# A two-layer cross-attention kernel: other orders of work in the early steps and at the end, other PSUM banks for turned scores

**Profile.** One profiled execution on the slowest core, in us unless ns is written; L12 is line 12 of the kernel. 1 busy time (PEld: TensorE's weight loads), 2 busy tenths in 40 slices (PEclk: granted clock), 3 DMA queues, 4 the chain that ended last, 5 costly groups with the idle time before them and its releaser, 6 DMA issues.

```text
span 223.5 us, 7319 instructions
## 1 busy us (share of the span) xinstructions
PE 213.1 (95%) x2348; PEld 163.5 (73%) x2348; DVE 175.5 (79%) x1301; ACT 143.2 (64%) x312; POOL 179.8 (80%) x232
## 2 busy tenths in 40 slices
PE   7979998999999999999999999999999999999991
PEld 7646765887787777877788778887777777777760
DVE  3699798978788786885877856776779898989962
ACT  3577566675785768655675567757665657574753
POOL 7797799897979979897796768756977979697951
PEclk9999999999999999999999999999999999999998
DMA  5505163000000000000000000000000100000002
GB/s 182 196 13 155 33 203 121 5 1 26 0 3 25 3 23 6 0 26 0 16 12 3 24 4 1 26 3 23 5 28 0 50 4 24 26 25 28 23 4 94
DMA packets 7814, 8.09 MB, mean 36 GB/s; under 512 B 1632, under 2 KB 7136, under 8 KB 7776
## 3 DMA queue, kind: packets, MB, share of 16 engines
q1 hardware_dynamic: 7488, 7.35, 10.3%
q10 hardware_dynamic: 288, 0.27, 0.4%
HBM read 4.60 MB, written 1.05 MB: 25 GB/s over the span
## 4 chain that ended last, share of the span: by engine, by line
PE 83%; POOL 4%; DVE 4%; DMA 2%; ACT 2%; issue 2%; SPq 1%; POOLq 0%; ACTq 0%
PE E L313 16%; PE S L264 14%; PE O L290 13%; PE D L448 6%; PE D L313 5%; PE S L313 3%; PE D L388 3%; PE D L431 3%; PE D L440 3%; PE D L389 3%; POOL t_sb L1203 3%; PE D L411 2%; PE O L485 1%; PE O L484 1%; PE D L362 1%
## 5 line engine op out<-in xcount | busy, mean ns | idle before, releaser
L1203 POOL TENSOR_TENSOR t_sb<-t_sb,mx 128x512 f32<-128x512 f32 x128 | 130.2, 1041 | 27.7 <-DVE t_sb L912 16.0
L674 ACT ACTIVATE p_sb<-E 128x512 f32<-128x512 f32 x80 | 47.8, 597 | 43.5 <-PE E L313 42.8
L912 DVE TENSOR_SCALAR_CACHE_REDUCE t_sb<-S 128x128 f32<-128x128 f32 x256 | 55.8, 286 | 15.6 <-PE S L264 15.6
L910 DVE CUSTOM_DVE_ANT_0 t_sb<-S,mb 128x128 f32<-128x128 f32 x256 | 56.2, 284 | 7.7 <-PE S L264 7.7
L313 PE MATMUL E<-ident,t_sb 128*128 128x128 f32 x320 | 49.8, 278 | 1.4 <-ACT q_sb L740 1.1
L313 PEld LDWEIGHTS E<-ident,t_sb 128*128 128x128 f32 x320 | 35.5, 141 | 21.1 <-POOL t_sb L1203 14.4
L264 PE MATMUL S<-kbd,q_sb 32*128 32x512 f32 x256 | 36.5, 639 | 0.5 <-ACT q_sb L740 0.4
L290 PE MATMUL O<-p_sb,v_aug 128*32 128x128 f32 x960 | 32.4, 276 | 0.0
L290 PEld LDWEIGHTS O<-p_sb,v_aug 128*32 128x32 f32 x960 | 24.4, 109 | 6.1 <-issue 5.2
L674 ACT ACTIVATE p_sb<-D 128x512 f32<-128x512 f32 x31 | 18.5, 598 | 5.2 <-PE D L313 5.1
L910 DVE DVE_READ_ACCUMULATOR2_ANT mx<- 128x1 f32 x256 | 21.4, 83 | 0.0
(11 more groups left out here) (160 smaller groups left out, 343.9 us busy)
## 6 DMA issues: line engine op xcount, KB each, us to landing
kbd<-k_sb SPq DMA_DIRECT2D x60, 32.0 KB, 1.8
x_all<-in_x SPq DMA_DIRECT2D x8, 128.0 KB, 3.6
m_all<-in_mask SPq DMA_DIRECT2D x8, 128.0 KB, 3.8
cT<-in_ctxT SPq DMA_DIRECT2D x2, 512.0 KB, 4.9
out_dram<-y_out SPq DMA_DIRECT2D x7, 128.0 KB, 1.9
wT<-in_w SPq DMA_DIRECT2D x1, 512.0 KB, 4.7
rep<-in_rows ACTq DMA_DIRECT2D x1, 256.0 KB, 4.2
wT<-in_w SPq DMA_DIRECT2D x1, 256.0 KB, 4.5
```

The costliest lines, as they stand in the source:

```text
L674: A(p_sb[:, u % RP], turn_bank(n, r)[:], ACT.Exp).then_inc(s_exp, 1)
L910: last = V.tensor_tensor_reduce(t, s, mb[:, n % RM], 1.0, -3.4e38, ALU.add, ALU.max, top)
L912: last = V.tensor_scalar(t, s, 1.0, None, ALU.mult, ALU.max, accum_out=top)
L1203: G_.tensor_tensor(t, t, mx[:, u % RT].unsqueeze(2).to_broadcast([128, UH, S]), ALU.subtract).then_inc(s_sub, 1)
```

**Timings so far.**

- median of 3 runs: 225.01 us (224.85 to 225.13)
- the profiled execution: 225.3 us, span 223.5 us
- TensorE busy: 213.1 us (95%)
- VectorE busy: 175.5 us (79%)
- GpSimd busy: 179.8 us (80%), 130.2 us of it in 128 subtractions
- ScalarE busy: 143.2 us (64%)
- granted TensorE clock: 0.996

**Computes.**

```python
# layer 0: masked self-attention, gated memory, feed-forward of 512
t = layer_norm(x, g1, be1)
q, k, v = heads(t @ Wq.T + bq), heads(t @ Wk.T + bk), heads(t @ Wv.T + bv)
p = softmax(q @ k.T / sqrt(8) + (1 - mask) * -1e9)
x = x + (p @ v) @ Wo.T + bo + (ctx @ Wg.T + bg)
x = x + relu(layer_norm(x, g2, be2) @ W1.T + b1) @ W2.T + b2
# layer 1: queries from x, keys and values from ctx, no mask
o = softmax(q1(x) @ k1(ctx).T / sqrt(8)) @ v1(ctx)
out = layer_norm(o @ W_o.T + b_o + x, gamma, beta)
```

**Modification.** Unit 1 is turned into bank S1 instead of S0, and unit 3 into S0 instead of E, in the middle steps. In steps 2 and 4 the turn of `xn` and the projection `qk` come earlier; in step 4 `turn(4,1)` and the second norm of group 0 go to step 5, which gets an order of its own on TensorE and ScalarE. GpSimd's `mask_bias`, `biased_x3` and inverse roots stand at other places, `biased_x3` in even steps ahead of `subtract(n, 3)`. Late norms are turned in the free half of bank O instead of D0, which drops waits on `s_y`. The outputs have a ring of four buffers instead of two. At the end, the norms of groups 11 and 12 are turned later, that of 12 has a tile `xn12`, `norm_13` goes before `normalise(30)`, and `shift_14` into `stats_last`. ScalarE's functions follow TensorE's orders. The diff without them and without the ring of outputs:

```diff
@@ -154,19 +154,21 @@
...
         RAMP = 4
-        in_d1 = lambda n, r: n < RAMP or late(n if r == 1 else n + 1)
+        in_d1 = lambda n, r: n < RAMP + (r == 1) or late(n if r == 1 else n + 1)
...
             if r == 1:
-                return D_ps[1] if in_d1(n, 1) else S_ps[0]
-            return D_ps[1] if r == 3 and in_d1(n, 3) else E_ps
+                return D_ps[1] if in_d1(n, 1) else S_ps[1]
+            if r == 3:
+                return D_ps[1] if in_d1(n, 3) else S_ps[0]
+            return E_ps
...
-        SUM_IN_D0 = NORM_IN_D0 = NG0 + 1
+        SUM_IN_D0 = NORM_IN_O = NG0 + 1
         sum_at = lambda G: O_ps[:, TG:2 * TG] if G < NG0 else (S_ps[2] if G == NG - 2 else D_ps[0] if G >= SUM_IN_D0 else D_ps[1])[:, 0:TG]
-        norm_at = lambda G: (O_ps if G in (NG - 4, NG - 2) else D_ps[0])[:, TG:2 * TG] if G >= NORM_IN_D0 else D_ps[1][:, 0:TG]
+        norm_at = lambda G: D_ps[1][:, 0:TG] if G <= NG0 else (O_ps if G <= NG - 5 or G == NG - 3 else D_ps[0])[:, TG:2 * TG]
         norm_b_of = lambda G: norm_b_tiles[G] if G in norm_b_tiles else (stats_b, mv_b, ve_b, rstd_b, nmr_b)
...
@@ -296,11 +300,11 @@
...
                 if r == 0 and n > 0:
-                    pe.wait_ge(s_exp, UN * n - 1 if in_d1(n - 1, 3) else UN * n)
+                    pe.wait_ge(s_exp, UN * n - 1)
                 if r == 0 and n == 0:
...
                 if r == 3 and n == LATE - 1:
-                    pe.wait_ge(s_y, NORM_IN_D0 - NG0)
+                    pe.wait_ge(s_y, 1)
                 if r == 1 and n == 0:
...
@@ -308,7 +312,10 @@
...
                 if r == 3:
-                    pe.wait_ge(s_exp, UN * n + (2 if in_d1(n, 3) else 3))
+                    if in_d1(n, 3):
+                        pe.wait_ge(s_exp, UN * n + 2)
+                    else:
+                        pe.wait_ge(s_max, UN * (n + 1) + 1)
                 for i in range(UH):
...
@@ -338,28 +345,25 @@
...
                 if G == 0:
-                    pe.wait_ge(s_exp, UN * RAMP)
+                    pe.wait_ge(s_exp, UN * RAMP + 2)
                 elif first_layer(G + 3):
                     pe.wait_ge(s_tT, G + 4)
-                if G == NG - 3:
+                if G == NG - 4:
+                    pe.wait_ge(s_xn12, 1)
+                elif G == NG - 3:
                     pe.wait_ge(s_xn13, 1)
...
-                    pe.wait_ge(s_xn2, G + 1 - (G > NG - 3))
-                if NORM_IN_D0 <= G < NG - 4:
-                    pe.wait_ge(s_x2, G + 2)
-                    if any_group(G + 5):
-                        pe.wait_ge(s_q, G + 5)
-                    if G == NG - 5:
-                        pe.wait_ge(s_stb, NG - 2)
+                    pe.wait_ge(s_xn2, G + 1 - 2 * (G > NG - 3))
+                if G == NG - 5:
+                    pe.wait_ge(s_aTt, turned_by_dve(LAST - 2))
                 elif G == NG - 4:
-                    pe.wait_ge(s_aTt, turned_by_dve(LAST - 2))
+                    pe.wait_ge(s_xn13, 1)
                 elif G >= NG - 3:
-                    pe.wait_ge(s_y, (NG - 5 if G == NG - 3 else NG - 4) - NG0 + 1)
+                    pe.wait_ge(s_y, G - 2 - NG0 + 1)
                 for b in range(2):
-                    last = transpose(norm_at(G)[:, half(b)], (xn13 if G == NG - 3 else xn2)[:, half(b)], ident[:])
+                    last = transpose(norm_at(G)[:, half(b)], (xn12 if G == NG - 4 else xn13 if G == NG - 3 else xn2)[:, half(b)], ident[:])
                 last.then_inc(s_R2, 1)
...
@@ -457,10 +461,6 @@
...
                         pe.wait_ge(s_x2, G)
-                        if G == NG - 3:
-                            pe.wait_ge(s_y, G - 3 - NG0 + 1)
-                        elif G - 2 >= NORM_IN_D0:
-                            pe.wait_ge(s_y, G - 2 - NG0 + 1)
                     else:
...
@@ -550,13 +552,25 @@
...
                 else:
-                    turn_xn(m + 1)
+                    qk(m + 1)
                     turn(n - 1, 3)
-                    qk(m + 1)
                 turn(n, 0)
-                if n == RAMP:
-                    turn(n, 1)
-                    turn_xn2(0)
+                values(n - 1)
+            def first_early_step(n):
+                m = n // 2
+                scores(n)
+                turn(n - 1, 1)
+                turn(n - 1, 2)
+                v_project(m)
+                attn_out(m - 1)
+                turn_xn2(m - 2)
+                turn(n - 1, 3)
+                turn(n, 0)
+                hidden_a(m - 2)
+                turn(n, 1)
+                hidden_b(m - 2)
                 values(n - 1)
...
@@ -605,17 +619,14 @@
...
                 turn(n - 1, 3)
-                if n == LAST:
-                    turn_xn2(m - 4)
                 values(n - 2)
...
                     turn(n, 0)
-                    attn_out(NG - 2)
+                    values(n - 1)
                     turn(n, 1)
-                    values(n - 1)
                     return
                 if odd:
-                    if NORM_IN_D0 <= m - 4:
+                    if NORM_IN_O <= m - 4:
                         turn_xn2(m - 4)
...
@@ -633,24 +644,28 @@
...
                     ramp_step(n)
+                elif n == RAMP + 1:
+                    first_early_step(n)
                 elif n < LATE:
...
             turn(LAST, 2)
+            attn_out(NG - 2)
             of_29 = sum_at(NG - 2)[:, half(1)]
...
             values(LAST, (0,))
+            values(LAST, (1,))
             o_back(LAST - 1)
-            values(LAST, (1,))
+            turn_xn2(NG - 5)
+            turn_xn2(NG - 4)
             attn_out_30()
...
             residual(last_sum(1), LAST_G - NG0, 1)
-            turn_xn2(NG - 4)
             turn_xn2(NG - 3)
...
@@ -1018,6 +1045,9 @@
...
                     last = V.bn_stats(stats[:, b], last_sum(b))
+                    if b == 0:
+                        shift_14()
                 last.then_inc(s_stb, 1)
...
@@ -1094,16 +1124,14 @@
...
                     sum_x2(0)
-                elif n == RAMP:
-                    norm_shift_b(0)
                 scores_max(n, 2)
                 scores_max(n, 3)
-                if odd:
-                    norm_shift_a(m + 2)
-                if n == 3:
+                if n <= 2:
+                    norm_shift_a(n + 1)
+                if n == 2:
+                    stats_of_x(4)
+                elif n == RAMP:
                     stats_of_x2(0)
-                elif n == RAMP:
-                    stats_of_x(4)
...
@@ -1131,6 +1159,8 @@
...
                     turn_and_normalise(n - 2)
+                if n == RAMP + 1:
+                    norm_shift_b(0)
                 scores_max(n, 0)
...
@@ -1178,11 +1208,10 @@
...
             turn_and_normalise(LAST - 2)
+            norm_13()
             normalise(LAST - 1)
-            norm_13()
             stats_of_x2(NG - 2)
             turn_and_normalise(LAST)
-            shift_14()
             stats_last()
...
@@ -1281,43 +1309,51 @@
...
                 m = n // 2
-                if any_group(m - 2):
+                if n == 2:
+                    rstd_of_a(3)
+                elif n == RAMP:
+                    mask_bias(n + 1)
+                elif any_group(m - 2):
                     rstd_of_b(m - 2)
...
                 subtract(n, 2)
+                if n > RAMP:
+                    if first_layer(m - 1):
+                        biased_x(m - 1)
+                    if first_layer(m - 3):
+                        biased_x3(m - 3)
+                    if n + 1 < NB:
+                        mask_bias(n + 1)
+                subtract(n, 3)
+                if n <= RAMP:
+                    if n == RAMP:
+                        rstd_of_b(0)
+                    biased_x(m - 1)
+            def odd_step(n):
+                m = n // 2
                 if RM <= n + 1 < NB:
                     mask_bias(n + 1)
-                subtract(n, 3)
-                if first_layer(m - 1):
-                    biased_x(m - 1)
-            def odd_step(n):
-                m = n // 2
                 if first_layer(m - 2):
                     biased_x2(m - 2)
-                if first_layer(m - 3):
-                    biased_x3(m - 3)
                 subtract(n, 0)
                 subtract(n, 1)
-                if first_layer(m + 2) and n > 1:
+                if first_layer(m + 2) and n > 3:
                     rstd_of_a(m + 2)
                 subtract(n, 2)
-                if RM <= n + 1 < NB:
-                    mask_bias(n + 1)
                 subtract(n, 3)
...
                 m, odd = divmod(n, 2)
-                if odd and NORM_IN_D0 <= m - 3 < NG - 4:
+                if odd and NORM_IN_O <= m - 3 < NG - 4:
                     rstd_of_b(m - 3)
...
                     subtract(n, r)
-                if odd and first_layer(m - 3):
-                    biased_x3(m - 3)
```

More of the change, by code:

```diff
@@ L26 @@
 NT, OW, VW = NH // 2, HD + 1, 32
-RT, RP, RV = 6, 12, 3
+RT, RP, RV, RY = 6, 12, 3, 4
```

(80 more changed lines are left out.)

**Forecast.** The prediction took TensorE to bound the kernel almost everywhere the change acts. Its sum was 225.0 - 1.4 (early steps) - 0.7 (xn13 at the end) - 0.5 (late norms) = 222.4 us, range 219.6 to 225.4 us.

**Outcome.** The kernel now needs 1.3% less time.

The changed kernel takes 221.85 us (221.84 to 222.32, 4 runs), beside 225.04 us of the kernel before on the same chip. The ratio is 0.9865, 95% interval 0.9847 to 0.9882: faster by 1.35%. The profiled execution took 221.84 us, its span is 220.0 us, before 225.3 and 223.5.

The account below looks back on a forecast made before the run.

Parts of the forecast that it names:

- The middle steps: Scores of batch 6 to 22: other banks for units 1 and 3 and other GpSimd orders bring 0 us.
- the chain is nearly all TensorE: Scores of batch 6 to 22: 112.8 us, 7.05 us per step, nearly all TensorE work that the change keeps.
- The early steps: Steps 2 to 4: idle time won by moving roots and work, together 1.4 us.
- The term for step 4: Step 4: the root of group 0's second norm, ahead of two GpSimd subtractions, goes behind all four; 0.71 us won.
- The mis-sized term: Steps 2 and 3: the same 0.71 us won again, as an estimate.
- the work moved to step 5: Step 5: turn(4,1) and the second norm cost TensorE the same there, so only idle time is won.
- The end: Before the reciprocal of batch 30: VectorE does xn13 inside its 1.6 us of idle time; 0.7 us won.
- Late norms without waits: Late steps: turns of late norms lose their waits; 0.5 us, an estimate shared with turns leaving the last step.
- The prediction's other half: Last step: turns of late norms leave it; part of the 0.5 us estimate.
- The way to the other side: 16 middle steps: VectorE late by 0.3 us each brings 4.8 us back, 227.2 us; slower by over 0.2% had chance 0.18.

**Why the prediction was right, and where it was wrong.**

The prediction gave 222.4 us by removed waits at both ends; measured were 221.85 us against 225.04 before. The direction and the total held, but the largest single piece of the gain was not in the sum. The pieces that were in it measured 2.05 us where 2.6 were forecast, and the middle gave 1.22 where 0 was; that the total came so near is in part luck.

- **The middle steps, counted as 0 us: wrong.** The step that failed was to take "the chain is nearly all TensorE" for "TensorE has no waiting there". From the scores of batch 6 to those of batch 20 the kernel went from 101.42 to 100.20 us, 1.22 us. This is the main cause of the measured outcome, and it needs two parts of the change together. With the old banks and all else changed the stretch took 101.32 us; with the new banks and GpSimd's sums where they stood, 101.06 us (in two kernels, one built from each side); with both, 100.20 us. The mechanism: turn(n,0) shared bank E with turn(n-1,3), so its weight load had to wait for ScalarE's exponential of that unit. In all 14 steps the load started 0.11 us behind the exponential's end, and in step 11 the turn came 0.95 us behind hidden_a instead of 0.87. With that gone, turn(n,1) of an odd step met a subtraction that three sums of 0.7 us held up (it started 0.53 us behind turn(n,0) instead of 0.43), and only with two of these sums moved to another place, ahead of the last subtraction of the even step, did both waits go. The kernel with only the banks put back took 223.16 us, 1.3 us more than the changed one.
- **The early steps, 1.4 us: right in cause for step 4, too large for steps 2 and 3.** Measured were 1.04 us from scores(2) to scores(6), and 0.93 by putting these steps back on all engines. The term for step 4 was 0.71 us, the root on GpSimd ahead of subtractions that TensorE waits for: steps 4 and 5 gained 0.76 us together, and putting back only VectorE's and GpSimd's orders (norms, roots and masks together) cost 0.76 us over steps 2 to 5. The mis-sized term is the same 0.71 us again for steps 2 and 3, an estimate: they gained 0.28 us, and not by a root, as with VectorE and GpSimd put back they still took 10.83 us, against 11.27 before. That the work moved to step 5 costs TensorE there what it cost before left out a new wait: scores(5) starts 2.62 us sooner, but the next step is 1.50 us longer, 0.63 us of that a wait for GpSimd, whose root, sums and mask now stand in a row. Taking one mask out of that row (0.30 us, 0.50 with the gaps around it) made that step 0.51 us shorter.
- **The end, 0.7 us for xn13: right, and 0.53 us in size.** With norm_13 alone put back behind the reciprocal of batch 30, the stretch from scores(31) to the end took 16.88 us, as before (16.91), instead of 16.38. The last 0.2 us do not come through because TensorE is next in line: it reaches its matmul of batch 31 (L499) at 214.04 us, and VectorE has had the data ready since 213.45 + 0.31 = 213.76.
- **Late norms without waits, 0.5 us as an estimate: 0.48 us in the trace**, as 0.45 and 0.46 us won in steps 27 and 29 and 0.43 given back in step 30 to a wait for GpSimd. The prediction's other half, that turns leave the last step, earned nothing that shows: with norm_13 alone put back the end took its old time. That the wait went is read from the two traces, and why is open: the norm moved to another bank, and ScalarE now writes it out ahead of its copy of the values (v_aug), so that it is done 0.56 us before TensorE's attn_out starts. The old wait guarded the left half of bank D0 against a reader of its right half. The Trainium skill, "PSUM — Partial Sum Buffer", section "PSUM bank collisions raise a hardware error", states that two engines may not access one bank and quadrant at once, not even in disjoint columns. No run here shows a collision; the traces show a wait on that guard that made a step 0.45 us longer.
- **The way to the other side, VectorE's maximum or biased_x3 late by 0.3 us in each middle step, 227.2 us: did not come.** In step 11 of the changed kernel VectorE has done the first unit's maxima by 82.1 us, and TensorE turns unit 3 of step 10 into S0 at 82.83. Even steps take 7.07 us with biased_x3 in them and, in the kernel with GpSimd's sums where they stood, 7.07 without.

**What to carry to other kernels.**

When TensorE is shown as busy throughout, compare the distance between two of its instructions with that of the same instructions where nothing shares their bank, and look at its weight loads: waits of 0.05 to 0.1 us in each step are in no row of its matmuls and made 1.2 us here, but the weight loads stood idle for 0.28 us ahead of that turn in six of the seven odd steps. Two waits that end almost together must be taken away together; here the new banks alone gave 0.36 us in the middle, GpSimd's new order alone 0.10, both together 1.22. Work moved to another step is to be priced there, beside what already stands in that engine's row: of 2.62 us won in one step 1.50 came back in the next.

**What the runs showed of the hardware.**

A short wait cost TensorE more than itself. In the kernel before with only the new banks, the turn that waited for its subtraction in step 11 started 0.10 us late and shows 0.66 us where turns in the flow show 0.60; the next matmul followed 0.16 us later than in the flow (1.03 us for the two turns, 0.87 in the changed kernel). GpSimd's root of a 128x2 tile takes 0.71 us, as long as a sum of 128x256 (0.73 us), so its place in the queue mattered as much as that of a large operation.
